# Reordering three engines' work where the second attention of a transformer kernel opens

### Which function is being tuned?

```python
x = x + 0.5 * ffn0(layernorm(x))      # gated: silu(x Wg + bg) * (x Wu + bu), then Wd
x = x + attn0(layernorm(x))           # 32 heads of 16, 8 key heads, causal
x = x + 0.5 * ffn0(layernorm(x))
x = x + 0.5 * ffn1(layernorm(x))      # one 512 x 512 product, weights unpacked from 6-bit codes
x = x + attn1(layernorm(x))           # 32 heads of 128, 8 key heads, rotary positions, causal
x = x + 0.5 * ffn1(layernorm(x))

def layernorm(x): m, v = mean(x), var(x); return (x - m) / sqrt(v + 1e-5)
```

### What was edited?

Three lists of work are put in another order. On ScalarE, weight pieces 6 and 7 move from before the copies of the first two token tiles to behind them, and pieces 8 and 9 from before the second square root to behind it and the load of the exponential's table. On VectorE, the fourth stage's first residual and its statistics move ahead of the low parts of its third and fourth tile. On GpSimd, pieces 6 to 9 wait until all four tiles of the attention are normalised, and pieces 10 and 11 until the first query's low part is there.

```diff
-PIECES_FIRST, PIECES_EARLY, PIECES_FREE = 3, 8, 10
+PIECES_FIRST, PIECES_EARLY, PIECES_LATER, PIECES_FREE = 3, 6, 8, 10
...
-    def finish(self, dve, s, residual):
+    def finish(self, dve, s, residual, started=False):
...
-        residual(first[0])
+        if not started:
+            residual(first[0])
         for t in first[1:]:
-            if s.APART:
+            if s.APART and (t > 1 or not started):
                 sums(t - 1)
...
-    def norm_vector(self, dve, s):
+    def norm_vector(self, dve, s, between=None):
...
             self.normalise(dve, s, todo)
+        if between is not None:
+            between(0)
+            dve.wait_ge(s.x_new, 1)
+            self.statistics(s.next, 0)
         for m in todo:
             self.low_part(dve, s, m)
...
-        pr.norm_vector(dve, self)
...
-        pr.finish(dve, self, residual)
+        if self.tiles < NT:
+            pr.norm_vector(dve, self)
+            pr.finish(dve, self, residual)
+            return
+        pr.norm_vector(dve, self, between=residual)
+        pr.finish(dve, self, residual, started=True)
...
         pr.norm_scalar(act, self, first)
-        for piece in PIECES_AHEAD[PIECES_EARLY:PIECES_FREE]:
+        for piece in PIECES_AHEAD[PIECES_EARLY:PIECES_LATER]:
             self.split_hi(act, piece, nc.scalar.copy, self.w_hi_act)
         pr.deviations(act, self, second)
         pr.load_table(act, ACT.Exp)
+        for piece in PIECES_AHEAD[PIECES_LATER:PIECES_FREE]:
+            self.split_hi(act, piece, nc.scalar.copy, self.w_hi_act)
         pr.norm_scalar(act, self, second)
...
-        for piece in PIECES_AHEAD[PIECES_EARLY:PIECES_FREE + 2]:
+        pool.wait_ge(self.norm.normed, NT)
+        for piece in PIECES_AHEAD[PIECES_EARLY:PIECES_FREE]:
+            self.split_lo(pool, piece)
+        pool.wait_ge(self.t_lo, self.rotations.index(("q", 0)) + 1)
+        for piece in PIECES_AHEAD[PIECES_FREE:PIECES_FREE + 2]:
             self.split_lo(pool, piece)
```

### What does the profiler show before the change?

How to read it: one execution, slowest core, us unless ns; L and a number is a source line. 1 busy time by engine, 2 the same in 40 slices (tenths; PEclk the granted TensorE clock), 3 DMA queues, 4 the chain that set the end, 5 groups by cost and what they waited for, 6 DMA issues and landing times.

```text
span 616.3 us, 9605 instructions; the slowest of 8 cores (604.3 to 616.3 us)
## 1 busy us (share of the span) xinstructions
PE 584.9 (95%) x3489; PEld 485.4 (79%) x3489; DVE 357.3 (58%) x862; ACT 317.1 (51%) x667; POOL 333.6 (54%) x253
## 2 busy tenths in 40 slices
PE   7999999899999999899999979899999999999986
PEld 6888887877666666898888769779899989989765
DVE  5343004468677604432232677888687878777854
ACT  4533333235565652433332254877777777776540
POOL 2998565110033440458764282597697769657311
PEclk9999999988888888789999999999999999999999
DMA  8833201353553211733220084233343333332000
GB/s 237 253 103 103 53 0 40 75 83 75 89 94 68 50 32 53 199 96 104 98 51 2 21 249 107 69 98 110 86 104 104 85 104 103 90 99 53 1 0 35
DMA packets 29182, 53.53 MB, mean 87 GB/s; under 512 B 9040, under 2 KB 9936, under 8 KB 29008
## 3 DMA queue, kind: packets, MB, share of 16 engines
q1 hardware_dynamic: 28752, 52.33, 32.9%
q10 hardware_dynamic: 384, 0.59, 0.8%
HBM read 44.65 MB, written 0.52 MB: 73 GB/s over the span
## 4 chain that ended last, share of the span: by engine, by line
PE 77%; DVE 12%; ACT 3%; DMA 3%; POOL 2%; issue 1%; SPq 1%; DVEq 0%; ACTq 0%
PE ps L586 20%; PE ps L601 10%; PE ps L1761 6%; PE ps L1857 6%; PE ps L1792 5%; PE ps L1832 5%; PE ps L1150 4%; PE ps L1131 3%; PE ps L1748 3%; PE ps L1775 3%; PE ps L1100 3%; DVE ps L1271 2%; PE ps L1804 2%; PE ps L1032 2%; PE ps L1067 2%; DVE n_st L317 1%
## 5 line engine op out<-in xcount | busy, mean ns | idle before, releaser
L720 DVE SCALAR_TENSOR_TENSOR f_h<-ps,f_bias,f_silu 128x512 f32<-128x512 f32 (+1 forms) x24 | 16.8, 706 | 115.2 <-ACT f_silu L695 115.2
L586 PE MATMUL ps<-xh,f_hi 128*128 128x512 f32 (+1 forms) x208 | 77.2, 371 | 3.4 <-DVE xl L402 1.9
L586 PE MATMUL ps<-xh,f_lo 128*128 128x512 f32 (+1 forms) x208 | 76.6, 368 | 0.0
L586 PE MATMUL ps<-xl,f_hi 128*128 128x512 f32 (+1 forms) x208 | 76.6, 368 | 0.0
L744 POOL TENSOR_TENSOR f_lo<-f_raw,f_hi 128x1024 fp32r<-128x1024 f32 x22 | 53.9, 2448 | 36.5 <-ACT f_hi L656 36.3
L1271 DVE CUSTOM_DVE_ANT_0 ps<-ps,a_causal 128x512 f32<-128x512 f32 (+3 forms) x128 | 58.6, 521 | 4.2 <-PE ps L1100 4.0
L1727 POOL TENSOR_TENSOR r_al<-r_raw,r_ah 128x512 fp32r<-128x512 f32 x40 | 52.4, 1327 | 13.8 <-ACT r_ah L1721 12.0
L1355 ACT ACTIVATE a_p<-ps 128x512 f32<-128x512 f32 (+1 forms) x96 | 44.1, 525 | 22.5 <-PE ps L1135 22.3
L1907 DVE TENSOR_SCALAR r_p<-r_p,r_inv 128x512 f32<-128x512 f32 x64 | 54.6, 894 | 1.1
L771 POOL TENSOR_TENSOR f_hl<-f_h,f_hh 128x512 fp32r<-128x512 f32 (+1 forms) x24 | 29.9, 1249 | 44.7 <-ACT f_hh L700 44.6
L695 ACT ACTIVATE f_silu<-ps,f_bias 128x512 f32<-128x512 f32 (+1 forms) x24 | 15.4, 652 | 73.3 <-PE ps L586 73.3
(11 more groups left out here) (191 smaller groups left out, 1721.0 us busy)
## 6 DMA issues: line engine op xcount, KB each, us to landing
r_raw<-in_at_w SPq DMA_DIRECT2D x80, 256.0 KB, 2.8
f_raw<-in_ffn_w SPq DMA_DIRECT2D x18, 769.0 KB, 5.2
a_raw<-in_at_w SPq DMA_DIRECT2D x10, 256.0 KB, 4.8
a_q<-n_xn SPq DMA_DIRECT2D x12, 128.0 KB, 4.1
x<-in_x SPq DMA_DIRECT2D x4, 256.0 KB, 4.9
r_rope<-in_rope SPq DMA_DIRECT2D x1, 1024.0 KB, 9.4
a_k<-a_kh SPq DMA_DIRECT2D x14, 64.0 KB, 2.3
f_raw<-in_ffn_gu_last SPq DMA_DIRECT2D x2, 384.0 KB, 3.9
```

Of the source, the lines that this page charges most:

```text
L586: last = self.nc.tensor.matmul(pr.ps[:, bank, tok], w[buf][:, cols], x[:, c, tok], start=(c == 0 and a == 0), stop=(c == C - 1 and a == 2))
```

### What were the times without the change?

| what | us |
|---|---|
| device time, median of 3 runs | 621.85 (621.05 to 621.93) |
| the profiled execution, device time | 618.12 |
| its span on the slowest core, core 5 | 616.3 |
| spans of the 8 cores in it | 604.3 to 616.3 |
| TensorE busy, 356 to 372 us (granted clock 0.89) | 12.43 of 16.00 |
| TensorE busy, 372 to 388 us (granted clock 1.00) | 14.33 of 16.00 |
| GpSimd busy, 356 to 372 us | 13.78 of 16.00 |

### What was expected?

No engine was full; a chain of handovers bounded the opening of the second attention. Terms 2.3 + 2 + 0.7 - 0.8 + 0.6 = 4.8 us, with 0.3 us counted as lost later, led to 617.3 us, range 615.4 to 620.3 us.

### What happened to the run time?

The kernel now needs 1.2% less time.

The changed kernel took 614.35 us in the median (613.95 to 614.65 us, but for one run of 631.01 us) against 621.45 us for the kernel before: a ratio of 0.9883 (95% interval 0.986 to 0.9905), some 7.1 us less. It is faster by 1.2%, more than forecast: the forecast was 617.3 us, with a range from 615.4 us.

What follows compares the result with a forecast made beforehand.

Steps and rivals of the forecast that it cites:

- the sum: Opening of the second attention, up to the first scores: 2.3 + 2 + 0.7 - 0.8 + 0.6 = 4.8 us sooner.
- the rotation: VectorE's rotation beside GpSimd, ahead of the first scores: 1.71 us drops to some 0.7 us, of which 0.6 us counts.
- the two weight splits: ScalarE, between the table load and the second token copies: splits costing 1.25 us, partly in waiting time, so 0.8 us lost.
- the 0.3 us to be lost later: Behind the scores: GpSimd's held weight pieces must be done beside VectorE's softmax, counted as 0.3 us lost.
- Copies ahead of the weight pieces: ScalarE's first token copies, no longer behind a transfer wait and two splits: first low parts come about 2.3 us sooner.
- the early first residual: VectorE, fourth stage: the first residual moved early brings the first statistics, and all behind them, 0.7 us forward.
- GpSimd held back: Second normalisation on VectorE: with GpSimd idle there, tiny instructions are no longer stretched, 2 us off.
- The second key fill: TensorE's key product of the third and fourth tile, at 375.66 us before, should begin 4.2 us sooner.
- The rival for a slower kernel: Held GpSimd lags through the heads, refills the weight ring late, stalls TensorE: 624 us; slower by over 0.2%: chance 0.05.

Runs made afterwards that it cites:

- repeated changed kernel: The changed kernel run once more, unaltered, on another chip, against the kernel before on that chip: 604.11 us against 610.66 us, a ratio of 0.9891.
- repeated runs: The changed kernel and the kernel before, each run once more unaltered on one chip: ratios to the kernel before there of 0.9891 and 1.001.

### Why was the prediction right and where it missed?

The main cause of the measured 7.1 us: GpSimd's weight subtractions no longer run beside VectorE's second normalisation and the query's rotation, and this lets the earlier token copies count. In the kernel before, the normalised tokens were begun 21.1 to 21.6 us after the first product of the fourth stage on every core, right behind GpSimd's last subtractions there (20.8 to 20.9 us), whether the first low parts started at 13.95 or at 15.97 us; in the changed kernel they were begun at 17.0 to 17.2 us. With the two GpSimd waits taken out of the changed kernel, and everything else left in, it took 614.21 us against 614.75 us for the kernel before on that chip, a ratio of 0.9995: the whole gain was gone. The forecast had the direction and put it on the right chain; its size was short, 4.5 us instead of 7.1, and the time fell 1.05 us below its range. The step that failed is the sum: the rotation was put at 0.6 us and gave 1.2, the two weight splits were to cost 0.8 us and cost 0.2, the 0.3 us to be lost later were not lost, and a sum made on one core was taken for the time of the slowest of eight.

Each step below is measured from the first product of the fourth stage, on core 5 of the kernel before and core 4 of the repeated changed kernel.

- *Copies ahead of the weight pieces, 2.3 us, and the early first residual, 0.7 us.* Together the first low parts came 2.65 us sooner (15.74 to 13.09 us), against 3.0. The early residual brought the first aggregation 1.2 us forward, but one tiny VectorE instruction then met GpSimd and took 1.16 us, so the first normalisation gained 0.3 us. With the residual put back alone, the key product of the third and fourth tile began 0.35 us later in the mean of the cores. So the copies gave their 2.3 us, and the residual about half of its 0.7.
- *GpSimd held back: 2 us off the second normalisation.* Right on the path: from the aggregation of the statistics to the start of the normalised tokens (n_xn) it went from 3.34 to 1.45 us, 1.89 us.
- *Two weight splits behind the table load: 0.8 us lost.* Only 0.2 us: from n_xn to the low parts it took 2.24 us, before 2.01 us. This term was mis-sized too.
- *The second key fill, the key product of the third and fourth tile, 4.2 us sooner.* It was 4.32 us (24.96 to 20.64 us).
- *The rotation without GpSimd: 0.6 us of its 1 us.* This term was mis-sized: TensorE's own fills were to hide part of it, and they hid none. From the second key fill to the first scores it went from 10.95 to 9.73 us, 1.2 us. Before, TensorE stood waiting for the query 1.0 us ahead of the scores, and all of that went; with the second GpSimd wait alone taken out this way took 10.94 us again on the four cores whose granted clock was 1.00 for its first 7 us.
- *0.3 us lost later, as GpSimd's held work comes beside the softmax.* Nothing was lost: first to last scores 202.2 and 202.1 us. The rival for a slower kernel, GpSimd falling behind through the heads, did not come about.

So on that one core the way to the first scores gave 5.5 us where the sum had 4.8, and the 0.3 us taken off it for later was not lost. The other step that failed is that the sum was made on one core and taken for the kernel's. In that profile the time from the first product of the fourth stage to the first scores (the opening) was 35.6 to 37.6 us on the eight cores, 36.3 in the mean, and core 5 with 35.9 was among the shorter. On all eight the granted clock fell somewhere in the opening, to between 0.50 and 0.56 over 2 us, after TensorE had waited 1.9 to 3.4 us; on core 5 this lay where the chain of waits names VectorE, and cost nothing, on core 3 it lay on the value fill behind the second transposes, and the key fill came 2.4 us after the transposes instead of 1.5 us. The forecast did not look at the other cores, and has no term for the clock. In the repeated changed kernel the clock stayed at 1.00 there and the openings are 30.3 to 30.9 us. That makes 5.4 to 5.8 us in the mean; the rest of the 6.55 to 7.1 us, 1.1 to 1.3 us, the openings do not show. In the repeated runs about 0.9 us of it is the slowest core's distance from the mean of the eight, which fell from 2.2 to 1.4 us; its cause is open.

The sum also added its terms as if each stood by itself. They do not: without GpSimd held the new ScalarE order gave nothing (mean opening 36.4 against 36.3 us before), since it moves four subtractions onto the normalisation; and with GpSimd held but ScalarE's old order back the kernel took 612.16 us against 614.75 (0.9958), the opening 33.9 us in the mean. Both together gave 0.9891 on another chip, so they are worth more than their sum. GpSimd's waits alone, with the old orders on both other engines, were not run.

### What carries over to other kernels?

Before an order is changed on one engine, ask when the work that it hands on will start on the others: copies moved ahead of weight splits were worth 0 us until the subtractions behind those splits were held as well. Where a chain of tiny VectorE instructions sets the path, keep GpSimd's long ones away from it with a wait, if they have slack. And make the sum on every core of the profile, and in the granted clock, before taking one core's saving for the kernel's. The same holds between runs: with the residual put back the opening was 0.8 us longer, and more than half of that was a granted clock of 0.81 instead of 1.00.

### What did the runs show of the hardware that I had not expected?

A VectorE instruction on 128x2 numbers can take until the GpSimd instruction beside it ends. With both GpSimd waits taken out, and GpSimd subtracting beside the second normalisation, the tiny instructions n_v and n_t there took 1.26 and 1.11 us on one core instead of 0.15 and 0.16 us, one after the other, while the reciprocal between them kept to 0.15 us, and the low parts, which read one operand from PSUM, stayed at 1.27 us for two beside GpSimd. The Trainium skill (SBUF — State Buffer, section Who interferes with whom) says that a VectorE instruction with two SBUF inputs contends with a GpSimd instruction that reads SBUF, that one in a two-port mode, which tensor_scalar can enter, contends with GpSimd, and that one with at most one SBUF input outside these modes does not. The trace agrees: n_t has two SBUF inputs and took 1.11 us, n_v is a tensor_scalar and took 1.26 us, the reciprocal has one input and took 0.15 us.

TensorE's clock made a late normalisation dearer than its delay. In the same run, after waits of 2.20 and 0.66 us, with four transposes between them, the granted clock was 0.66 over the next 4 us, and the twelve products of a value fill took 2.7 us to issue (367.50 to 370.21 us) instead of 1.5 us (360.75 to 362.25 us, the last spacing taken as 0.12).

The landing of one 256 KB weight transfer differed by microseconds between cores of one run: ScalarE waited 0.64 us for it on core 3 and 2.40 us on core 5 of the kernel before, and 4.29 us on core 1 in the run with ScalarE's old order.
